# A transformer block with two-part softmax probabilities: the 32-bit exponential goes back into the scores' PSUM banks

## The diff under test

The high part is taken first and announced by a new semaphore, on which ScalarE itself waits. The 32-bit exponential is then written over the scores in PSUM, and `exp_done` moves to it. VectorE reads it there. Whoever overwrites these banks now waits for `pl_ready`, the end of the subtraction, in place of `exp_done`.

```diff
-                ge(act, pl_ready, 2 * n + half - 1)
-                nc.scalar.activation(p32[:, half, :], scores, ACT.Exp, scale=SC)
                 if half == 0:
                     ge(act, pv_done, n - 1)
                 nc.scalar.activation(ph[:, j, 2 * half:2 * half + 2, :], scores, ACT.Exp,
-                                     scale=SC).then_inc(exp_done, 1)
+                                     scale=SC).then_inc(high_done, 1)
+                act.wait_ge(high_done, 2 * n + half + 1)
+                nc.scalar.activation(scores, scores, ACT.Exp, scale=SC).then_inc(exp_done, 1)
...
                 nc.vector.tensor_tensor(pl[:, j, 2 * half:2 * half + 2, :].rearrange("p a b -> p (a b)"),
-                                        p32[:, half, :],
+                                        psum[:, 2 * half:2 * half + 2, :].rearrange("p a b -> p (a b)"),
                                         ph[:, j, 2 * half:2 * half + 2, :].rearrange("p a b -> p (a b)"),
                                         ALU.subtract).then_inc(pl_ready, 1)
...
             def kv(t):
-                    ge(pe, exp_done, b * 2 * H)
+                    ge(pe, pl_ready, b * 2 * H)
...
         def attn_t_pe(pe, b, t):
-                pe.wait_ge(exp_done, b * 2 * H)
+                pe.wait_ge(pl_ready, b * 2 * H)
...
         def scores_pe(pe, b, n, h, g, half):
-                pe.wait_ge(exp_done, 2 * (n - 1) + half + 1)
+                pe.wait_ge(pl_ready, 2 * (n - 1) + half + 1)
```

More of the change, by code:

```diff
@@ L183, in build @@
             mx_ready mx_done mh_done ml_done mT_ready m_row_s m_rows
-            sc_ready exp_done pl_ready pv_done
+            sc_ready high_done exp_done pl_ready pv_done
             up_ready gate_ready tanh_done t1_done h32_ready hid_done
@@ L196, in build @@
          mx_ready, mx_done, mh_done, ml_done, mT_ready, m_row_s, m_rows,
-         sc_ready, exp_done, pl_ready, pv_done,
+         sc_ready, high_done, exp_done, pl_ready, pv_done,
          up_ready, gate_ready, tanh_done, t1_done, h32_ready, hid_done,
```

## The computation

```python
xn = _layernorm(x)
scores = einsum('bhsd,bhtd->bhst', rope(q), rope(k)) * inv_sqrt_d + causal mask
probs = softmax(scores); attn = einsum('bhst,bhtd->bhsd', probs, v) @ wo
hidden = silu(xn @ wu) * (xn @ wg)            # 2048 wide, ternary weights
out = x + attn + hidden @ wd
```

## The kernel as it stood

| what | value |
|---|---|
| time, median of 3 | 878.42 us |
| profiled execution's span | 873.3 us |
| TensorE matmul busy | 715.7 us (82%) |
| VectorE busy | 649.0 us (74%) |
| ScalarE busy | 456.0 us (52%) |
| GpSimd busy | 455.4 us (52%) |
| subtraction into `pl`, L756, VectorE, 128 times | 186.3 us, mean 1456 ns |
| exponential to `p32`, L525, ScalarE, 128 times | 142.5 us, mean 1113 ns |
| exponential to `ph`, L528, ScalarE, 128 times | 142.6 us, mean 1114 ns |
| first sequence, starts of the first exponential of heads 1 to 15 | 186.45 to 265.45 us, 5.64 us a head |

### Profiler output for the unedited kernel

The page is one execution under the profiler, slowest core; times in us unless marked ns, Lnnn a source line. Parts: engine busy times, 40 slices in busy tenths (PEclk is TensorE's granted clock), DMA queues, the critical chain, the costliest instruction groups (busy, mean ns, idle before and its releaser), DMA issues.

```text
span 873.3 us, 15760 instructions
## 1 busy us (share of the span) xinstructions
PE 715.7 (82%) x5328; PEld 356.8 (41%) x5328; DVE 649.0 (74%) x931; ACT 456.0 (52%) x529; POOL 455.4 (52%) x396
## 2 busy tenths in 40 slices
PE   0443535689996999999968999999959999999698
PEld 0221211135443544445534544455525444555353
DVE  4559746969995579789972699788935797899622
ACT  2535437168883432298962421698925322989500
POOL 1236331889997311189993210499962111899900
PEclk9975657589998999999989999999979999999899
DMA  9700400010000100110001000200001001100001
GB/s 338 293 1 0 174 18 0 3 48 2 1 0 1 49 1 1 51 50 1 0 2 51 1 1 0 99 2 0 1 3 49 1 1 50 50 1 0 1 2 48
DMA packets 13947, 30.46 MB, mean 35 GB/s; under 512 B 1984, under 2 KB 3136, under 8 KB 12864
## 3 DMA queue, kind: packets, MB, share of 16 engines
q1 hardware_dynamic: 13888, 29.66, 9.2%
HBM read 25.33 MB, written 4.19 MB: 34 GB/s over the span
## 4 chain that ended last, share of the span: by engine, by line
issue 34%; POOL 27%; PE 24%; DVE 11%; POOLq 2%; ACT 1%; DMA 1%; DVEq 0%; SPq 0%; ACTq 0%
POOL hid_raw L324 10%; PE psum L1102 9%; PE psum L958 7%; POOL norm_a L334 5%; POOL late L337 4%; POOL hid_raw L327 4%; DVE mx L682 3%; PE psum L974 2%; PE psum L1004 2%; DVE p L634 1%; DVE t_up L842 1%; POOL t_gate L380 1%; PE psum L1120 1%; DVE t_up L836 1%; PE psum L1086 1%
## 5 line engine op out<-in xcount | busy, mean ns | idle before, releaser
L756 DVE TENSOR_TENSOR pl<-p,ph 128x1024 f16<-128x1024 f32 x128 | 186.3, 1456 | 16.3 <-ACT ph L528 14.8
L682 DVE TENSOR_REDUCE mx<-psum 128x2 f32<-128x1024 f32 x128 | 151.3, 1217 | 26.7 <-PE psum L1004 25.0
L525 ACT ACTIVATE p<-psum,coef 128x1024 f32<-128x1024 f32 x128 | 142.5, 1113 | 27.5 <-PE psum L1156 22.9
L1102 PE MATMUL psum<-late,hid_raw 128*128 128x512 f16 x512 | 127.8, 400 | 33.8 <-POOL hid_raw L327 27.9
L528 ACT ACTIVATE ph<-psum,coef 128x1024 f16<-128x1024 f32 x128 | 142.6, 1114 | 0.0
L324 POOL TENSOR_TENSOR hid_raw<-act_raw,one 128x512 f32 (+1 forms) x64 | 90.9, 1420 | 79.8 <-DVE act_raw L746 79.8
L1171 PE MATMUL psum<-xn_t,t_up 128*128 128x512 f16 x512 | 124.1, 386 | 7.1 <-DVE act_raw L741 7.1
L1171 PE MATMUL psum<-xn_t,t_gate 128*128 128x512 f16 x512 | 123.2, 384 | 0.0
L1004 PE MATMUL psum<-stk_raw 96*128 96x512 f16 x256 | 86.5, 424 | 40.9 <-DVE mx L682 39.2
L327 POOL TENSOR_TENSOR hid_raw<-act_raw,hid_raw 128x512 f32 (+1 forms) x64 | 112.5, 1758 | 10.0 <-POOL hid_raw L324 8.7
L958 PE MATMUL psum<-w_qkv,xn_t 128*128 128x512 f16 x384 | 100.4, 405 | 2.2 <-ACT xn_t L454 2.2
(11 more groups left out here) (110 smaller groups left out, 928.2 us busy)
## 6 DMA issues: line engine op xcount, KB each, us to landing
x_in<-x SPq DMA_DIRECT2D x5, 1024.0 KB, 5.4
hid_raw<-w_up_t SPq DMA_DIRECT2D x4, 1024.0 KB, 10.5
late<-w_gate_t SPq DMA_DIRECT2D x4, 1024.0 KB, 18.2
hid_raw<-w_down_t SPq DMA_DIRECT2D x4, 1024.0 KB, 9.0
late<-x SPq DMA_DIRECT2D x4, 1024.0 KB, 5.4
out<-late SPq DMA_DIRECT2D x16, 256.0 KB, 2.2
stk_raw<-wq SPq DMA_DIRECT2D x1, 1024.0 KB, 9.8
act_raw<-wo SPq DMA_DIRECT2D x1, 1024.0 KB, 23.2
```

Source lines behind the costliest of these rows:

```text
L525: nc.scalar.activation(p32[:, half, :], scores, ACT.Exp, scale=SC)
L682: nc.vector.tensor_reduce(mx[:, t, h:h + 2], psum[:, 2 * (g % 2):2 * (g % 2) + 2, :], AX.X, ALU.max).then_inc(mx_done, 1)
L756: nc.vector.tensor_tensor(pl[:, j, 2 * half:2 * half + 2, :].rearrange("p a b -> p (a b)"), p32[:, half, :], ph[:, j, 2 * half:2 * half + ...
L1102: m = nc.tensor.matmul(psum[:, DOWN_BANK[t], :], hid[:, e, s_, t * P:(t + 1) * P], t_down[:, e, :], start=k == 0, stop=k == 2 * ET - 1)
```

## Expected

The prediction took a loop between TensorE and ScalarE to bound each slot, with the subtraction entering it. From 878 us, adding 61 and 15 and taking off 26 gave 928 us; it predicted 930 us, range 905 to 956.

## Timing with the edit

New time over old: 1.037, so slower.

The changed kernel takes 910.22 us against 878.16 us for the kernel before on the same chip: a ratio of 1.037, 95% interval 1.0347 to 1.0393. It is 32 us slower. The profiled executions span 908.7 and 873.3 us, so their difference of 35.4 us is what the traces have to explain.

What follows compares the result with a forecast made beforehand.

Steps and rivals of the forecast that it cites:

- a loop between TensorE and ScalarE: In the slots before the change: this loop bounds a slot, 5.21 us a head, with the subtraction into the low part outside it.
- the subtraction enters the loop of a head: In the slots: the second half of the scores now waits for the subtraction, costed like the row maximum, 1.22 us.
- a head goes from 5.21 to 6.66 us: In the slots of three sequences: a head grows by about 1.45 us, to 6.66 us.
- The terms of the growth: Per head: subtraction from PSUM 1.22 us, its start some 0.11 us, ScalarE's wait for its own high part 0.14 us.
- 14 heads of three sequences make 61 us and the first sequence 15: Slots: 61 us over three sequences; in the first, already 5.64 us a head, 1.05 us for each of 14 heads.
- 26 us come back: At the down product: nearly all its 27.9 us wait for GpSimd goes, through slower slots and less contention.
- the fronts otherwise stay as they are: In the fronts: no change claimed apart from the down product's returned wait for GpSimd.
- The rival: In the slots: GpSimd sets the pace, freeing it returns 26 us, ending at 852 us; chance of faster by over 0.2%: 0.06.

## Looking back

### Why the prediction was right, and which sizes were off

The main cause of the 32 us is the later release of the scores' banks. TensorE used to overwrite a half of the scores when the second exponential had read it; now it waits for VectorE's subtraction, and in TensorE's list the up product stands behind those scores, tanh needs the up product, and the next second half stands behind tanh on ScalarE. The score products wait 69.5 us for the subtraction in the changed kernel; before, they never waited for it. With this wait alone put into the kernel before, and GpSimd's split of the hidden values cut to 32 of 512 columns, the kernel took 908.5 us; with the same cut and without the wait it took 845.5 us. So the wait alone costs 63.0 us, and it lengthens the slots by 66.4 us where the whole change lengthens them by 65.8. In the changed kernel 30.4 us of that came back outside the slots, where the 27.9 us that the down product had waited for GpSimd are gone. With the order of the exponentials alone changed it took 879.5 us against 877.1.

Point by point:

- That a loop between TensorE and ScalarE set the pace of a head before: this was half of it. With the exponentials of a half spaced 0.13 us wider a head grew by 0.12 us, so the loop had hardly any slack; but TensorE's own work was as tight, 54.63 us busy in 55 us of slots. The forecast did not name that second limit. It changes nothing for a change that lengthens the loop; for one that shortens the loop it would count, which no run here tried alone.
- That the subtraction enters the loop of a head, with its own 1.22 us: so it was; it takes 1.224 us in the mean, as long as the row maximum from PSUM that it was costed by.
- That a head goes from 5.21 to 6.66 us, 1.45 more: here two pieces of the loop were sized too large. (The terms of the growth were 1.22, 0.11 and 0.14 us, which is 1.47 and not 1.45.) A head takes 6.54 us and took 5.25, which is 1.29 more. The subtraction starts 0.04 us after the exponential, not the 0.11 us that the forecast took from no row, and tanh comes 2.42 us after the subtraction (601.07 to 603.49), where it came 2.51 us after the exponential. ScalarE's wait for itself was sized well, 0.14 forecast, 0.13 measured (1.14 us from start to start against 1.00 or 1.01).
- That 14 heads of three sequences make 61 us and the first sequence 15: the slots grew by 3 x 17.6 = 52.8 us and by 13.0 us, together 65.8 where 76 was forecast. (For the first sequence 6.66 less 5.64 us is 1.02 a head, not the 1.05 that was used.) The reason given for the slower heads of the first sequence, that VectorE also turns weights there, does not suffice: with that work in place and GpSimd's split of the hidden values cut, they took 5.24 us in place of 5.74.
- That 26 us come back because GpSimd no longer ends the slots late: 30.4 us came back, fronts and tail together. The down product's wait for GpSimd, 27.9 us before, is gone. The forecast gave two reasons, slower heads and less contention, and left open which. Slower heads alone are enough: with the release made later and the subtraction left in SBUF, 26.1 us came back. Less contention at the old pace was not run; with GpSimd's work cut and the heads of three sequences as fast as before, 23.0 us came back, which shows only what a GpSimd that ends in time is worth.
- That the fronts otherwise stay as they are: not quite, because of TensorE's clock. After the idle stretch behind the slots it had run the down product at a mean granted clock of 0.60 in the third sequence's front; now it runs at 1.00 and the 16 products take 3.61 us in place of 6.02. A later stretch of the same product went the other way, from 1.00 to 0.65 and from 5.34 to 8.10 us.
- Both sizes that were off made the forecast too high, by 10 us in the slots and by 4 us in the return; the medians differ by 3 us less than the profiled spans, and the sum of 928 was rounded to 930. So the measured 910.2 us lies 20 us under the forecast, inside its range of 905 to 956: the sign and the path were right, but the growth was 32 us where 52 was forecast.
- The rival, that GpSimd sets the pace of a head and its relief would make the kernel faster, fell: the kernel became slower, and with GpSimd's work cut in the kernel before, a head of the last three sequences still took 5.25 us. It was true of two other places: the first sequence, whose slots became 6.7 us shorter by that cut, and the fronts. That kernel took 845.5 us.

What the forecast used without seeing its weight is where the subtraction reads. The later release on its own made the kernel 965.2 us, 88 us slower than before; the subtraction read two operands from SBUF there, took up to 2.18 us beside GpSimd's work, TensorE waited up to 1.93 us for it, and the granted clock was 0.86 over 98 us of one sequence's slots. The whole change, which also moves one of these operands to PSUM, is 55 us faster than that; the other things that it adds, the order of the exponentials and ScalarE's wait for itself, gain nothing by themselves (879.5 against 877.1 us). Cutting GpSimd's work in place of moving the operand gave 56.7 us back. So the change made the wait that costs, and at the same time took the collision with GpSimd out of it. Of the 55 us, the share of the clock and the share of the longer subtraction were not taken apart.

That the two engines stand in each other's way agrees with the Trainium skill, "SBUF — State Buffer", section "Who interferes with whom": a VectorE instruction with two SBUF inputs contends with a GpSimd instruction that reads SBUF, and one with at most one SBUF input, outside the two-port modes, does not. In this case the same subtraction took 2.06 us with both operands in SBUF where GpSimd had begun to read just before it, and 1.23 us in the same position with one operand in PSUM; GpSimd's second operation on the hidden values (L327) went from a mean of 1758 ns before to 1156 in the changed kernel.

### What to carry to other kernels

Writing a result over its input saves a buffer but lengthens the life of the input's bank by every reader of the result: before doing it, follow who next writes the bank and what stands behind that writer in its engine's list. A wait that lands on an in-order engine costs what is behind it, not only what it guards. And when an operation moves onto the path that sets the pace, its contention with engines off the path counts for the first time: cost it by the time that it takes beside that engine's work (2.06 us here), not by its mean over the trace (1456 ns).

### What the runs showed that was not expected

- The same wait cost 88 us or 63 us, as GpSimd's work beside it was whole or cut: 965.2 us against 877.1, and with the split of the hidden values cut to 32 of 512 columns in both kernels 908.5 us against 845.5. In the slots alone it was 116.6 us or 66.4.
- GpSimd's split of the hidden values cost 33 us in a kernel in which GpSimd is 52% busy over the span, but for 51.42 of 55 us in the slots: with it cut, the kernel before took 845.5 us in place of 878.4.
- Issuing the up product ahead of the scores, meant to take it out of the loop, made the kernel before 47.6 us slower (924.7 against 877.1), since the up product's own bank was still being read.
- The 32-bit exponential into PSUM took 1088 ns in the mean, of 1024 columns of scores; into SBUF it had taken 1113 ns in the kernel before, and the 16-bit one into SBUF takes 1111 ns. The Trainium skill, "ScalarE: Activation LUTs", section "Step-by-step: what each stage is for", says that ScalarE writes to PSUM faster than to SBUF; the rows agree, by 23 to 25 ns.
